# A graph attention layer with residual and LayerNorm: scores shifted by a bound from the first step, features scaled in the projection

## The diff under test

The exponentials no longer use the largest score of all nodes but the largest of the first step plus 8 (`top`). Each step now copies its two scores from PSUM, ScalarE writes `v` into the last column of `whv`, and DVE multiplies the step's features by it as it takes them out of PSUM. All 16 steps are projected ahead of the aggregation on the tensor engine; on DVE the first three tiles of numerators stand between the last three steps. The multiplications on GpSimd fall away, `q` comes in two halves, the first mask comes in four pieces between the steps, and some loads of x change queues. The check on whether the spread of scores is safe for this form is made against the new bound.

```diff
@@ -38,7 +38,7 @@
...
@@ -48,15 +48,15 @@
     XT = 4
     WB = 2
     NX = RT // K
-    FIRST = RT // WB
-    VC = 4
...
-    EARLY = 48
-    ES = EARLY // K
-    PRODUCTS = NX - ES
-    HELD = 15
...
+    EARLY = 3
+    MARGIN = 8.0
+    PIECES = 2
     LAST = 8
     HALF = GR // 2
...
@@ -158,14 +158,14 @@
         proj = ctx.enter_context(nc.psum_tensor("proj", [P, 4, GR], fp32))
         turned_tiles = turned.rearrange("p b (u c) -> p b u c", u=2)
         tr = [proj[:, k, :] for k in range(TR)]
+        wh_steps = [t.rearrange("p b (w c) -> p (b w) c", w=WB) for t in (proj[:, 2:4, :], turned[:, :, :])]
...
@@ -299,12 +299,6 @@
         def load_adj(queue, s, b):
             queue.dma_start(adj_sb[quadrant(b), s % AR, :, :], adj_piece(s, b, 0, CQ)).then_inc(adj_in[s % AR], 16)
-        def load_adj_unit(queue, k, b):
-            width = LU * P
-            queue.dma_start(adj_sb[quadrant(b), 0, :, k * width:(k + 1) * width], adj_piece(0, b, k * width, width)
-                            ).then_inc(adj_unit_in[k], 16)
...
@@ -316,12 +310,10 @@
         @block.sync
         def _(sp):
             for u in range(NX // 2):
-                for b in range(2):
-                    load_x(nc.sync, u, b, x_in[u])
-            for k in range(UNITS):
-                for b in range(2):
-                    load_adj_unit(nc.sync, k, b)
-            for s in range(1, SLOTS):
+                for b in (0, 1, 3):
+                    if not pool_loads_x(u, b):
+                        load_x(nc.sync, u, b, x_in[u])
+            for s in range(SLOTS):
                 if s >= AR:
                     sp.wait_ge(mask_ready, (s - AR + 1) * UNITS)
                 for b in range(2):
...
@@ -369,25 +361,12 @@
             pool.wait_ge(zeroed, 1)
             nc.gpsimd.affine_select(out=ident[:, :], in_=ident[:, :], compare_op=ALU.not_equal, fill=1.0, base=0,
                                     pattern=[[-1, P]], channel_multiplier=1).then_inc(ident_ready, 1)
-            for u in range(NX // 2):
+            for u in range(1, SHIFT):
                 load_x(nc.gpsimd, u, 3, x_pool_in[u])
             nc.gpsimd.memset(eye[:, :, :], 0).then_inc(eye_zeroed, 1)
-            pool.wait_ge(wa_row_ready, 1)
-            for k in range(PRODUCTS):
-                wait_x(pool, ES + k)
-                nc.gpsimd.tensor_tensor(products[k], x_sb[:, ES + k, :, :],
-                                        wa_row[:, :].unsqueeze(1).broadcast_to([P, K, D]),
-                                        ALU.mult).then_inc(products_ready, 1)
-            pool.wait_ge(ones_ready, 1)
-            pool.wait_ge(v_ready, 1)
-            for k in range(0, RT, VC):
-                if k == EARLY:
-                    pool.wait_ge(ones_ready, 2)
-                piece = whv[:, k:k + VC, 0:D]
-                nc.gpsimd.tensor_tensor(piece, piece, v[:, k:k + VC].unsqueeze(2).broadcast_to([P, VC, D]),
-                                        ALU.mult).then_inc(whv_ready, 1)
+            for u in range(SHIFT, NX // 2):
+                for b in (1, 3):
+                    load_x(nc.gpsimd, u, b, x_pool_in[u])
             pool.wait_ge(rho_rows_ready, 1)
             pool.dma_start(rho_dram, rho_rows[:, :]).then_inc(rho_out, 16)
             pool.wait_ge(rho_out, 16)
...
@@ -414,11 +393,17 @@
         @block.scalar
         def _(act):
+            load_x(nc.scalar, 0, 2, x_in[0])
+            act.dma_start(w_sb[:, :], w_dram).then_inc(w_in, 16)
             act.dma_start(a_row.rearrange("p k d -> p (k d)"), a_dram.unsqueeze(0).broadcast_to([P, 2 * D])
                           ).then_inc(a_in, 16)
-            act.dma_start(w_sb[:, :], w_dram).then_inc(w_in, 16)
-            for u in range(NX // 2):
+            act.wait_ge(consts_ready, 1)
+            nc.scalar.activation(warm[:, :], eps_sb[:, :], ACT.Exp)
+            for u in range(1, NX // 2):
                 load_x(nc.scalar, u, 2, x_in[u])
+            for b in range(2, Q):
+                load_adj(nc.scalar, 0, b)
...
-            def mask_half(half):
-                act.wait_ge(adj_unit_in[0], 16 * Q)
-                bits = adj_sb[:, 0, :, half * P:(half + 1) * P].bitcast(i32)
-                words = mask_sb[:, 0, half, :].rearrange("p (m w) -> p m w", w=P)
-                nc.scalar.activation(words, bits, ACT.Relu, scale=MASK_SCALE
-                                     ).then_inc(mask_half_ready if half == 0 else mask_ready, 1)
+            def first_mask(l, piece):
+                act.wait_ge(adj_in[0], 16 * Q)
+                rows = slice(piece * (K * Q // PIECES), (piece + 1) * (K * Q // PIECES))
+                bits = adj_sb[:, 0, rows, l * P:(l + 1) * P].bitcast(i32)
+                words = mask_sb[:, 0, l, :].rearrange("p (m w) -> p m w", w=P)[:, rows, :]
+                last = nc.scalar.activation(words, bits, ACT.Relu, scale=MASK_SCALE)
+                if piece == PIECES - 1:
+                    last.then_inc(mask_half_ready if l == 0 else mask_ready, 1)
...
             def copy_x(t):
                 act.wait_ge(xt_psum, t + 1)
                 if t >= XT:
-                    act.wait_ge(wh_psum, (t - XT + 1) * (K // WB))
+                    act.wait_ge(wh_psum, t - XT + 1)
                 nc.scalar.copy(xt[t % XT], tr[t % TR]).then_inc(xt_ready, 1)
-            for b in range(2, Q):
...
+            def raise_scores(t):
+                act.wait_ge(scores_ready, t + 1)
+                act.wait_ge(shift_ready, 1)
+                tiles = slice(t * K, (t + 1) * K)
+                nc.scalar.activation(whv[:, tiles, FD], st[:, 0, tiles], ACT.Exp, bias=shift2[:, :],
+                                     scale=SLOPE).then_inc(v_ready, 1)
+            def raise_q(t, steps):
+                tiles = slice(t * K, (t + steps) * K)
+                nc.scalar.activation(q[:, tiles], st[:, 0, tiles], ACT.Exp, bias=shift8[:, :],
+                                     scale=1.0 - SLOPE).then_inc(q_ready, 1)
+            copy_x(0)
+            copy_x(1)
+            copy_x(2)
+            for t in range(NX):
+                raise_scores(t)
+                if 0 < t < NX - 2:
+                    copy_x(t + 2)
+                if t == 1:
+                    act.wait_ge(row_ready, 1)
+                    nc.scalar.activation(rho[:, 0, :], rho[:, 0, :], ACT.Exp, scale=-(1.0 - SLOPE)
+                                         ).then_inc(rho_first, 1)
+                elif t == 3 or t == 4:
+                    load_next(1, range(t - 1, t))
+                elif t == 7:
+                    raise_q(0, NX // 2)
+                elif t == 8 or t == 9:
+                    load_next(2, range(t - 6, t - 5))
+                if 9 <= t < 9 + LU * PIECES:
+                    first_mask((t - 9) // PIECES, (t - 9) % PIECES)
+                elif t == 13 or t == 14:
+                    load_next(3, range(t - 11, t - 10))
+            raise_q(NX // 2, NX // 2)
...
@@ -560,17 +564,17 @@
             nc.vector.memset(eps_sb[:, :], EPS).then_inc(consts_ready, 1)
             dve.wait_ge(w_in, 16)
-            dve.wait_ge(a_in, 16)
-            for k in range(2):
-                nc.vector.tensor_tensor_reduce(out=wa_prod[:, k, :], in0=w_sb[:, :], in1=a_row[:, 1 - k, :], scale=1.0,
-                                               scalar=0.0, op0=ALU.mult, op1=ALU.add,
-                                               accum_out=w_ext[:, FD + k:FD + k + 1]).then_inc(wext_ready, 1)
             nc.vector.reduce_sum(w_mid[:, :], w_sb[:, :], AX.X).then_inc(wmid_step, 1)
             dve.wait_ge(wmid_step, 1)
             nc.vector.tensor_scalar(w_mid[:, :], w_mid[:, :], 1.0 / D, None, ALU.mult).then_inc(wmid_step, 1)
             dve.wait_ge(wmid_step, 2)
             nc.vector.tensor_scalar(w_ext[:, 0:FD], w_sb[:, 0:FD], w_mid[:, :], None,
                                     ALU.subtract).then_inc(wext_ready, 1)
+            dve.wait_ge(a_in, 16)
+            for k in range(2):
+                nc.vector.tensor_tensor_reduce(out=wa_prod[:, k, :], in0=w_sb[:, :], in1=a_row[:, 1 - k, :], scale=1.0,
+                                               scalar=0.0, op0=ALU.mult, op1=ALU.add,
+                                               accum_out=w_ext[:, FD + k:FD + k + 1]).then_inc(wext_ready, 1)
             dve.wait_ge(eye_zeroed, 1)
             dve.wait_ge(ident_ready, 1)
...
@@ -580,51 +584,6 @@
             nc.vector.tensor_copy(turn[:, 0:FD], ident[:, 0:FD])
             nc.vector.tensor_scalar(turn[:, FD:D], ident[:, FD:D], 1.0, None, ALU.subtract)
             nc.vector.tensor_copy(turn[:, D:D + 1], ident[:, FD:D]).then_inc(turn_ready, 1)
-            dve.wait_ge(wa_psum, 1)
-            nc.vector.tensor_copy(wa_row[:, :], wa_ps).then_inc(wa_row_ready, 1)
-            def take_projection(t):
-                for k in range(t * (K // WB), (t + 1) * (K // WB)):
-                    dve.wait_ge(wh_psum, k + 1)
```

(195 more changed lines are left out.)

40 lines of the change are left out of this document (9 added, 31 removed).

## The program it belongs to

```python
# x [8192, 128], adj [8192, 8192] (0/1, with the diagonal), W [128, 128], a [256], all fp32
Wh = x @ W
e_src = Wh @ a[:128]
e_dst = Wh @ a[128:]
e = leaky_relu(e_src[:, None] + e_dst[None, :], 0.2)
e = where((adj > 0) | eye, e, -9e15)
h = softmax(e, axis=1) @ Wh
y = x + h
out = (y - mean(y)) / sqrt(var(y) + 1e-5)
```

## Baseline

| what | value |
|---|---|
| median of 3 runs | 950.67 us (950.54 to 951.97) |
| the profiled execution: time, span | 951.23 us, 949.4 us |
| tensor engine (PE) busy | 927.5 us, 98% |
| DVE busy | 911.7 us, 96% |
| ScalarE (ACT) busy | 509.4 us, 54% |
| GpSimd (POOL) busy | 70.8 us, 7% |
| numerators, L666 | 705.9 us busy in 1024 instructions, 0.69 us each |
| transposes of the mask, L639 | 179.3 us busy in 256, 0.70 us each |
| copies of 512 columns on ACT (L486) | 8.8 us busy in 15, 584 ns each |
| chain that ended last | PE 93%, DVE 3%, DMA 2% |

### One profiled run, no edit

One profiled execution on the slowest core, in us unless ns is written; L12 is line 12 of the kernel. 1 busy time (PEld: TensorE's weight loads), 2 busy tenths in 40 slices (PEclk: granted clock), 3 DMA queues, 4 the chain that ended last, 5 costly groups with the idle time before them and its releaser, 6 DMA issues.

```text
span 949.4 us, 8409 instructions
## 1 busy us (share of the span) xinstructions
PE 927.5 (98%) x2516; PEld 455.0 (48%) x2516; DVE 911.7 (96%) x1626; ACT 509.4 (54%) x246; POOL 70.8 (7%) x111
## 2 busy tenths in 40 slices
PE   8799999999999999999999999999999999999996
PEld 7434444444444444444444444444444444444785
DVE  4899999999999999999999999999999999999994
ACT  3665466463737556374664646465463746546340
POOL 4630000000000000000000000000010000000000
PEclk9899999999999999999999999999999999999998
DMA  9999999999999999999999999999999999999800
GB/s 265 312 347 349 343 271 345 268 352 302 312 346 277 347 263 352 293 310 347 260 346 267 346 308 305 342 268 346 266 346 304 302 347 261 346 271 337 269 12 15
DMA packets 276516, 281.63 MB, mean 297 GB/s; under 512 B 10080, under 2 KB 272736, under 8 KB 276464
## 3 DMA queue, kind: packets, MB, share of 16 engines
q1 hardware_dynamic: 136736, 136.53, 50.2%
q10 hardware_dynamic: 136192, 135.55, 49.6%
q0 software_dynamic: 3536, 8.95, 2.8%
HBM read 276.76 MB, written 4.23 MB: 296 GB/s over the span
## 4 chain that ended last, share of the span: by engine, by line
PE 93%; DVE 3%; DMA 2%; SPq 1%; issue 1%; ACT 0%; ACTq 0%; DVEq 0%
PE acc L917 85%; PE acc L926 3%; PE proj L926 3%; DMA adj_sb<-in_adj_dram 2%; DVE pt L666 2%; PE turned L943 2%; SPq L288 1%; DVE mask_t L639 0%; DVE whv L589 0%; ACTq L300 0%; DVE y L687 0%; PE proj L876 0%; DVE mask_t L645 0%; DVE stats L695 0%; SPq L305 0%
## 5 line engine op out<-in xcount | busy, mean ns | idle before, releaser
L917 PE MATMUL acc<-pt,whv 128*128 128x512 f32 x1920 | 832.1, 595 | 4.9 <-DVE pt L666 4.7
L666 DVE SCALAR_TENSOR_TENSOR pt<-rho,q,mask_t 128x512 f32<-128x512 f32 x1024 | 705.9, 741 | 7.7 <-PE acc L917 6.6
L917 PEld LDWEIGHTS acc<-pt,whv 128*128 128x128 f32 x1920 | 364.6, 191 | 460.0 <-issue 373.5
L442 ACT ACTIVATE mask_sb<-adj_sb 128x4096 uint8<-128x4096 int32 x127 | 455.9, 3610 | 161.1 <-DVE mask_t L639 118.7
L639 DVE STREAM_TRANSPOSE mask_t<-mask_sb 128x512 uint32<-128x512 uint32 x256 | 179.3, 701 | 0.0
L500 ACT ACTIVATE std<-mv,eps_sb 128x4 f32<-128x4 f32 (+1 forms) x17 | 5.1, 297 | 187.4 <-DVE mv L701 187.4
L406 POOL DMA_DIRECT2D out_dram<-o_sb x60 | 29.6, 499 | 526.6 <-ACT o_sb L508 526.4
L926 PE MATMUL proj<-pt,whv 128*128 128x256 f32 x128 | 37.1, 380 | 0.0
L926 PE MATMUL acc<-pt,whv 128*128 128x256 f32 x128 | 36.9, 379 | 0.0
L508 ACT ACTIVATE o_sb<-y,shift,rstd 128x128 f32<-128x128 f32 x61 | 25.2, 483 | 21.0 <-DVE shift L711 21.0
L399 POOL DMA_DIRECT2D rho<-rho_dram x15 | 8.6, 572 | 272.8 <-DVE pt L666 267.8
(11 more groups left out here) (80 smaller groups left out, 119.8 us busy)
## 6 DMA issues: line engine op xcount, KB each, us to landing
adj_sb<-in_adj_dram ACTq DMA_DIRECT2D x256, 512.0 KB, 13.9
adj_sb<-in_adj_dram SPq DMA_DIRECT2D x256, 512.0 KB, 13.1
rho<-rho_dram POOLq DMA_DIRECT2D x15, 256.0 KB, 6.3
out_dram<-o_sb POOLq DMA_DIRECT2D x60, 64.0 KB, 5.3
x_sb<-in_x_dram SPq DMA_DIRECT2D x16, 128.0 KB, 11.2
x_sb<-in_x_dram ACTq DMA_DIRECT2D x8, 128.0 KB, 9.3
x_sb<-in_x_dram POOLq DMA_DIRECT2D x8, 128.0 KB, 8.5
out_dram<-o_sb SPq DMA_DIRECT2D x6, 32.0 KB, 1.9
```

The lines of the kernel that those rows point to most:

```text
L442: nc.scalar.activation(words, bits, ACT.Relu, scale=MASK_SCALE).then_inc(mask_ready, 1)
L666: nc.vector.scalar_tensor_tensor(out=pt[:, n % PR, :], in0=rho[:, g % 2, :], scalar=q[:, t:t + 1], in1=mask_bytes[w % MT][:, :, k], op0=AL ...
L917: nc.tensor.matmul(acc[g % 2][:, :], whv[:, t, 0:D], pt[:, n % PR, :], start=t == 0, stop=t == RT - 1).then_inc(pt_used, 1)
```

## Timing with the edit

Faster: a run takes 0.59% less time than it did.

| | before | after |
|---|---|---|
| times, us | 950.54 to 951.97 (4, median 950.93) | 945.33 and 946.14 |
| ratio to before, 95% interval | | 0.9941 [0.9924, 0.9957] |
| span of the profiled execution, us | 949.4 | 943.5 |

The kernel is faster by 0.6%, 5 to 6 us.

The account below looks back on a forecast made before the run. The tensor engine bounds the kernel after its start. Step 1 near 17 us plus later terms makes 41.5; an equivalent start of 42.2 against 47.3 gains about 5 us: 945.6 us, range 942.0 to 949.8.

Parts of the forecast that it names:

- What sets the end: From 59 us on the tensor engine alone, 54.94 us a group of 64 tiles; only group 0's completion counts.
- The old start: Old group 0 ended as if unbroken from 47.3 us, though begun at 37.5: numerators at 1.33 us beside GpSimd, projection copies between.
- The round trip of a step: Each of 16 projection steps: DVE copy 0.2, ScalarE exponential 0.3, multiplication out of PSUM 0.7; with gaps 1.35 us.
- Step 1: Projection step 1 on the changed kernel's start, said to be done near 17 us.
- The terms after it: After step 1: fourteen steps 18.9 us, mask pieces 2.4, DMA issues 0.4, mask transpose and diagonal 1.4, two numerators 1.4.
- Four pieces of the first mask: Pieces of 0.96 us between ScalarE's 0.58 us copies, said to add 2.4 us to the start.
- The 42.2: Equivalent start of unbroken tensor engine work in the changed kernel, us; put near 42, against 47.3 before.
- The forecast gain of 5.1 us: Earlier equivalent start of the tensor engine, 47.3 - 42.2, called about 5 us; steady groups untouched.
- Slot 0 of the adjacency: There at 28.1 us before, needed at about 28 in the changed kernel; a small wait at most.
- The bound from the first step: Bound at the start of the changed kernel, said to be spread near 14 us; no gain of its own stated.
- The way to the other side: DVE-ScalarE ping-pong at 1.8 us a step, clock at 0.71: 6 and 3 us more, 954 us; slower 0.11.

## Afterwards

### Why the prediction was right, and where its steps were off

**The main cause.** The gain is the removal of GpSimd's multiplications from beside DVE's numerators. With them a numerator took about 1.33 us, without them 0.74 to 0.75. In the 22 us from 36 to 58 DVE made 15 numerators before and 23 after. The measure used here is the end of tile 72, counted from 0: the ninth of group 1 and the last ahead of the first turn of sums. It ended at 109.93 us in the old kernel and at 102.73 in the changed one. With the multiplications alone cut in the old kernel to one column of 128, which leaves the features unscaled, it ended at 102.75. With 16 such multiplications put into the changed kernel, for which nothing waits, it ended at 109.11 and the time rose from about 945.7 to 952.1 us. Each of these ends is of one trace, and traces of kernels that are the same up to the sums differed by 0.6 and 0.8 us.

**What sets the end.** The prediction said that after the start the tensor engine alone sets the end, 54.94 us a group, so that only the time at which group 0 is complete counts. This held: the groups of the changed kernel also take 54.94, and the 5.27 us by which group 1 passed its first turn earlier are still there in every later group. The time was forecast at 945.6 us and measured at 945.33 and 946.14.

**The old start.** The prediction named the slow numerators beside GpSimd and the projection copies between them as what kept the tensor engine from unbroken work. The first was right. The copies do stand there, three pairs of 0.64 to 0.67 us, but with all steps ahead of the numerators the old kernel took 951.2 us, ratio 0.9998 [0.9989, 1.0008]: the same work of DVE in another place.

**The round trip of a step.** The prediction added up a copy, an exponential and a multiplication out of PSUM to 1.35 us a step, with the multiplication at 0.7 from a PSUM read of 0.74. The step took 1.33 us, with 0.69 for the multiplication, 0.30 for the exponential, and DVE idle for 0.37 between. But that is also the pace of the old kernel's steps, which had no round trip, and the tensor engine was busy for 9.87 of the 10 us from 20 to 30: its work set the pace, and the round trip fitted behind it. Step 1 was through at 17.0 us, as forecast.

**The terms after it.** Four pieces of the first mask were to cost 2.4 us over those 1.35 a step. Three steps in a row took 1.61 or 1.62 us instead of 1.33, about 0.9 us in all, and the fourth piece ran beside DVE's transpose of the mask. Numerators and mask transposes were charged in full, though the tensor engine began its first tile at 36.18 beside them. The terms added up to 41.5 us, and 42.2 was used; for the 0.7 between them no term stands. The 42.2 meant that unbroken work would be worth a start at that time. Reckoned back from tile 72 as the prediction did for the old kernel, 102.73 - 7.72 for nine tiles - 54.94 = 40.1. Here the prediction was too dear by 2.1 us.

**The step that was missing.** Nothing in it said that ScalarE, which works in order, takes the sums of group 0 only behind the mask of slot 11 of the adjacency (a slot is 2 MB, 8 tiles). As the tensor engine came 7.2 us earlier and the adjacency did not, ScalarE waited 3.17 us for that slot and the tensor engine 1.70 us for the sums; the turn after it took 0.24 us more than usual. That is 1.9 us given back. With the sums taken ahead of that mask the tensor engine did not stand still there, and group 5 turned at 381.31 us instead of 383.80, of which 0.8 us is a head start that this execution had at its first tile.

**How the sum came out.** The forecast gain of 5.1 us, 2.1 more at tile 72, 1.9 given back and 0.6 less at the very end, behind the last output tile, make 5.9 us, which is what lies between the two profiled executions (951.23 and 945.33). The prediction had none of the last three. The two large ones cancel almost whole, so the time was hit better than its terms, and that is luck.

**Slot 0 of the adjacency.** It was said to be needed at about 28 us with a small wait at most. The first piece of the mask began at 27.39 with no wait for it, where the old kernel's ScalarE had stood 2.53 us. The gain is not from here: the old kernel with the multiplications cut still stood 2.60 us there and had its tile 72 as early as the changed one.

**The bound from the first step.** The prediction gave it no price of its own. Alone in the old kernel it gave 949.4 us, ratio 0.9977 [0.9960, 0.9993], and a tile 72 that came 1.2 us earlier: the 4.05 us wait for the spread of the largest score went, but a wait of 2.49 us for a projection came in its place, and the first numerator did not move. It is a condition for the rest, since features can be scaled as they are taken only if the bound is there.

**The way to the other side.** The rival named was a round trip of 1.8 us a step together with a fall of the clock under full tiles. Neither came: the step took 1.33 us, and the granted clock from 30 to 60 us was 1.00, where it had been 0.71 from 40 to 50. In the old kernel the tensor engine had been busy 5.40 of the 10 us ahead of that stretch, in the new one 7.51. The old fall of the clock is not the cause of the gain either: between 34 and 62 us the old tensor engine stood six times, 4.7 us in all, for a numerator, and the chain of waits runs over DVE until 59.46 us.

**What stays open.** The old kernel with the multiplications cut took 947.5 us at the median, 946.5 to 949.5, the changed kernel 945.33 and 946.14. Their ratios to the old kernel, 0.9967 [0.9953, 0.9981] and 0.9941 [0.9924, 0.9957], overlap, so it is not shown that the rest of the change is worth anything in the whole time, nor that it is worth nothing; the early bound, with 2.2 us when alone, could be part of it. Between the profiled executions the difference is 1.1 us, of which 1.0 is the longer stall at the sums (2.69 us against 1.70); why slot 11 was there 1.2 us later was not measured.

### What to carry to other kernels

When a long stretch is bound by one engine, reckon the start as the time from which unbroken work would give the first group's end; what lies ahead of that engine is then one number. Work put on GpSimd because it has time to spare is paid by DVE if it falls beside DVE instructions with two inputs in SBUF; do such work in the instruction that takes the data out of PSUM, or at a time when DVE does something else. When a start is pulled ahead, look at what the in-order engines do next behind a DMA wait: the copy that sat there harmlessly may now be what the bottleneck waits for.

### What the runs showed of the hardware

Beside GpSimd's 128x512 multiplications, DVE instructions with two inputs in SBUF took 1.33 to 1.49 us instead of 0.69 to 0.75. Those with one input (transpose, 0.70) or with one in PSUM and one in SBUF (0.69) took the same. The Trainium skill, "SBUF — State Buffer", section "Who interferes with whom", says that a DVE instruction with two SBUF inputs contends with a GpSimd instruction that reads SBUF, and one with at most one SBUF input outside the 2-port modes does not. The trace agrees with both halves.

The Trainium skill, the same page, section "Summary: rules for kernel authors", says that of such a pair the second to issue is fully blocked until the first finishes. The measurement differs. The two engines ran at one pace, DVE at 1.31 us a numerator (four in 5.23 us) and GpSimd at 16.05 / 12 = 1.34 us a multiplication, while GpSimd's multiplications with no numerators beside them came at 4.98 / 4 = 1.25 and DVE's numerators alone, in the changed kernel, at 2.69 / 4 = 0.67. A strict alternation would have given 1.92 us for one of each, so the block did not last a whole GpSimd instruction each time; the measurement decides. The rows of the old kernel, and the last of the changed one:

```profile
19.68 4.98 POOL L379 TENSOR_TENSOR pt<-x_sb,wa_row 128x512 f32<-128x512 f32 x4 [12.99 <-DMA x_sb<-in_x_dram]
33.36 16.05 POOL L389 TENSOR_TENSOR whv<-whv,v 128x512 f32<-128x512 f32 x12 [8.70 <-ACT v L469]
44.73 5.23 DVE L666 SCALAR_TENSOR_TENSOR pt<-rho,q,mask_t 128x512 f32<-128x512 f32 x4
```

```profile
98.13 2.69 DVE L623 SCALAR_TENSOR_TENSOR pt<-rho,q,mask_t 128x512 f32<-128x512 f32 x4
```

The granted clock was 0.71 from 40 to 50 us in the old kernel and 1.00 in the changed one. It was 0.83 from 30 to 50 us with the multiplications added to the changed kernel, and 0.83 from 30 to 40 us with them cut from the old one. From 30 to 40 us the tensor engine was busy for 5.40 us in the old kernel, 7.51 in the changed one, 7.05 with the multiplications added and 7.61 with them cut; the last had been busy for 2.92 of the 5 us from 25 to 30. While DVE was the slower of the two engines the fall cost nothing that can be seen: the old kernel with the multiplications cut had its tile 72 as early as the changed one.
